# Edge attention: one maximum over two slots of spread scores in place of one for each slot

## What was changed

`max_of_slot(k)` becomes `max_of_slots(k)`: it waits for the spreads of slots k and k + 1, reads both banks in one reduction of 128 x 1024 elements and writes the 4 x 2 maxima. It then counts two slots as taken at once. It is called for k = 0, where slot 0 alone was taken, and for k = 2, where slot 3 was taken. TensorE's program is unchanged.

```diff
-            def max_of_slot(k):
+            def max_of_slots(k):
                 def work(g, j, r):
-                    dve.wait_ge(S.spread, SLOTS * g + k + 1)
-                    nc.vector.tensor_reduce(slot_best[:, j, :, k], spread_ps[:, k % 2, :, :], AX.X, ALU.max
-                                            ).then_inc(S.slot_maxed, 1)
+                    dve.wait_ge(S.spread, SLOTS * g + k + 2)
+                    nc.vector.tensor_reduce(slot_best[:, j, :, k:k + 2].rearrange("p h k -> p k h"), spread_ps[:], AX.X, ALU.max
+                                            ).then_inc(S.slot_maxed, 2)
                 return work
...
-            pipeline(dve, NG, [(1, score_edges), (0, max_of_slot(0)), (-2, load_tile("total")), (-1, lower), (0, max_of_slot(1)),
-                               (2, leak), (0, max_of_slot(2)), (0, load_tile("best")), (-2, accumulate),
-                               (0, max_of_slot(3)), (4, prepare), (0, raise_best)], unroll=B)
+            pipeline(dve, NG, [(1, score_edges), (0, max_of_slots(0)), (-2, load_tile("total")), (-1, lower),
+                               (2, leak), (0, load_tile("best")), (-2, accumulate),
+                               (0, max_of_slots(2)), (4, prepare), (0, raise_best)], unroll=B)
```

## What the kernel has to compute

```python
xl = (x @ Wl).reshape(n, H, D)          # n = 1250, H = 4, D = 64
xr = (x @ Wr).reshape(n, H, D)
msg = xl[src] + xr[dst]
act = jnp.where(msg > 0, msg, NEG_SLOPE * msg)
e = jnp.einsum('ehd,hd->eh', act, att)
m = jax.ops.segment_max(e, dst, num_segments=n)
p = jnp.exp(e - m[dst])
denom = jax.ops.segment_sum(p, dst, num_segments=n)
alpha = p / (denom[dst] + 1e-16)
out = jax.ops.segment_sum(alpha[..., None] * xl[src], dst, num_segments=n)
```

## The kernel as it stood

| | before |
|---|---|
| median of 3 runs, us | 1832.44 (1832.16 to 1838.05) |
| profiled execution: its own time, us | 1827.89 |
| profiled execution: span, us | 1825.4 |
| granted TensorE clock, mean of the span | 0.942 |
| busy: TensorE / VectorE / ScalarE / GpSimd | 83% / 65% / 31% / 37% |
| first and last start of the maximum (L1461), us | 1094.5, 1572.4 |
| maxima (L1461): number, busy us | 200, 136.6 |

### Its profile

One profiled execution on the slowest core, in us unless ns is written; L12 is line 12 of the kernel. 1 busy time (PEld: TensorE's weight loads), 2 busy tenths in 40 slices (PEclk: granted clock), 3 DMA queues, 4 the chain that ended last, 5 costly groups with the idle time before them and its releaser, 6 DMA issues. The chain is left out here.

```text
span 1825.4 us, 24810 instructions
## 1 busy us (share of the span) xinstructions
PE 1522.9 (83%) x6797; PEld 905.9 (50%) x6847; DVE 1180.6 (65%) x3023; ACT 558.9 (31%) x1605; POOL 670.6 (37%) x824
## 2 busy tenths in 40 slices
PE   1579898999955999999966748989888989679997
PEld 0244476545542444444435635656555656345554
DVE  8669899599560111111116839988888888479895
ACT  3585420011111000000002116666666666311110
POOL 4000000111012566666304357777767776000000
PEclk9999999999957999999997979999999999789999
DMA  8000000321128666666122112111222133200001
GB/s 322 1 1 0 1 1 1 139 64 36 37 74 316 209 224 212 208 209 212 32 80 88 52 58 58 57 56 56 49 52 52 58 50 44 110 9 12 35 23 43
DMA packets 61209, 152.58 MB, mean 84 GB/s; under 512 B 15737, under 2 KB 26992, under 8 KB 60982
## 3 DMA queue, kind: packets, MB, share of 16 engines
q0 software_dynamic: 22960, 58.07, 11.9%
q1 hardware_dynamic: 23718, 71.25, 10.7%
q10 hardware_dynamic: 14432, 22.16, 3.6%
HBM read 116.83 MB, written 34.43 MB: 83 GB/s over the span
## 5 line engine op out<-in xcount | busy, mean ns | idle before, releaser
L1103 PE MATMUL hidden_ps<-ixing_and_expert_weights,token_turned 128*128 x544 | 237.8, 596 | 0.2
L1426 POOL DMA_INDIRECT left_of_edge<-left_rows,gather_index x200 | 192.6, 963 | 86.6 <-issue 47.2
L1062 POOL DMA_INDIRECT edge_rows<-edge_row,source_i x160 | 189.0, 1181 | 48.8 <-issue 48.8
L1529 ACT ACTIVATE edge_value<-left_of_edge,edge_value 128x64 f32<-128x64 f32 x800 | 195.8, 336 | 0.1
L1177 DVE TENSOR_TENSOR expert_hidden<-hidden_ps,expert_bias 128x512 f32<-128x512 f32 x17 | 11.8, 691 | 258.9 <-PE hidden_ps L1103 258.9
L1103 PEld LDWEIGHTS hidden_ps<-ixing_and_expert_weights,token_turned 128*128 128x128 f32 x544 | 102.7, 191 | 123.5 <-issue 123.5
L610 PE MATMUL chunk_fields<-high_one_hot,low_one_hot 125*128 125x440 f32 x320 | 127.8, 558 | 21.2 <-ACT high_one_hot L542 19.6
L901 PE MATMUL node_product<-mix,ixing_and_expert_weights 128*128 128x512 f32 x320 | 138.9, 593 | 1.9 <-PEq L99 1.9
L1461 DVE TENSOR_REDUCE slot_best<-score_spread_ps 128x4 f32<-128x512 f32 x200 | 136.6, 684 | 4.5 <-PE score_spread_ps L1586 4.3
L1432 POOL TENSOR_TENSOR weighted_message<-leaky_message,att_rows 128x1024 f32<-128x1024 f32 x50 | 117.5, 2350 | 16.1 <-DVE leaky_message L1469 14.7
L1601 PE MATMUL message_ps<-left_of_edge,ident 128*128 128x256 f32 x400 | 122.8, 390 | 0.0
(11 more groups left out here) (347 smaller groups left out, 2611.1 us busy)
## 6 DMA issues: line engine op xcount, KB each, us to landing
ixing_and_expert_weights<-in_L_ffn_w SPq DMA_DIRECT2D x8, 4096.0 KB, 16.4
expert_weight<-in_L_ffn_w POOLq DMA_DIRECT2D x8, 2048.0 KB, 8.9
token_rows<-zeros SPq DMA_DIRECT2D x17, 512.0 KB, 7.4
slot_token<-token_rows ACTq DMA_DIRECT2D x17, 512.0 KB, 3.6
expert_rows<-expert_result ACTq DMA_DIRECT2D x17, 512.0 KB, 2.7
x_nodes<-in_x SPq DMA_DIRECT2D x9, 512.0 KB, 8.5
out<-x_nodes SPq DMA_DIRECT2D x9, 512.0 KB
expert_bias<-in_L_ffn_b SPq DMA_DIRECT2D x8, 512.0 KB, 17.4
```

Source lines behind the costliest of these rows:

```text
L1062: pool.indirect_dma_start(out=edge_rows, in_=c.edge_row[:, j, :], in_offset=None, out_offset=bass.IndirectOffsetOnAxis(ap=c.edge_address[: ...
L1103: ins = pe.matmul(hidden_ps[:, j, cols], token_turned[:, j, k, :], weight1[:, buffer, k, cols], start=(k == 0), stop=(k == KT - 1))
L1426: pool.indirect_dma_start(out=left[:, j, k, :], out_offset=None, in_=left_rows, in_offset=bass.IndirectOffsetOnAxis(ap=index[:, j, k:k + 1 ...
L1529: ins = nc.scalar.mul(value[:, j % B2, k, h, 0:HW], left[:, j, k, h * HW:(h + 1) * HW], value[:, j % B2, k, h, HW:HW1])
```

## On the chip

The kernel now needs 4.3% more time.

The change made the kernel slower: 1912.64 us (median of 4 runs, 1902.42 to 1918.91) against 1832.3 us (1830.55 to 1838.05), a ratio of 1.0427 with a 95% interval of 1.0376 to 1.0479.

A forecast was written before the change was run, and what follows sets the result against it. A loop of waits between TensorE and VectorE was taken to set the pace. About 1.75 us of waits a group, less perhaps 0.15 from the clock, gave 1.6 us x 50 = 80 us on 1832.4: 1912 us, between 1888 and 1932.

The forecast's parts named there:

- 1.75 us of waits: Attention loop, each group: three lengthenings on the loop, 0.75, 0.5 and 0.5 us, from joint reading and freeing of two buffers.
- the clock: TensorE, busy a smaller share, may be granted more than 0.93 to 0.97, giving back perhaps 0.15 us a group.
- a loop of waits between TensorE and VectorE: Attention loop, 9.6 us for each of 50 groups: waits between the two set the pace, no engine is full.
- The other way out: TensorE's idle 1.3 us a group absorbs the later buffers, VectorE's 0.3 us counts in full: near 1817 us; chance of faster 0.03.
- the later release of the bank: Spread of slot 2 waits for the whole first maximum, 1.2 us in place of 0.68: 0.5 us a group.
- the longer last maximum: Last maximum, on the loop after the accumulation, grows from 0.68 to 1.2 us: another 0.5 us a group.
- member building: Four VectorE instructions after the last maximum, taken at their mean of 4 x 433 ns in the loop's 9.4 us.
- the first maximum that waits for slot 1: Start of the group's first maximum: waits for slot 1's spread, ending near 1316.2 instead of starting at 1315.43: 0.75 us later.
- the second pair: Merged maximum of slots 2 and 3, the last one on the loop: 0.68 to 1.2 us, 0.5 us a group.
- the gain of the merging: VectorE: one reduction of 1024 elements takes 1213 ns, two of 512 take 2 x 684; 0.15 us saved twice a group.

## Looking back

### Why the prediction of 1912 us came out right, and where its sum was wrong

The time, 1912.6 us, was met almost exactly, and the main mechanism was the right one, but so close a hit was luck: errors in the sum cancelled. Forecast for each group were 1.75 us of waits less 0.15 given back by the clock. Measured were 1.88 us of waits, less 0.68 given back by instructions of VectorE that the forecast had left as they were, plus 0.23 from groups below full clock and at the turns of VectorE's unrolled loop.

A usual group, in what follows, is one at full clock, away from the turns of VectorE's unrolled loop.

**The main cause: the first two banks are freed together, and late.** TensorE's spread of slot 2 needs the bank of slot 0. The merged maximum starts only when slot 1 has been spread too, and frees the bank 1.2 us later; TensorE, which works its list in order, waits 1.39 us in every usual group, where it did not wait before, and the sum product, the accumulation, the raising of the best and the next group's spreads all come after it. With the wide instruction split again into two narrow ones at the same place, but with the joint wait and release kept, the kernel took 1920.2 us; with the same two instructions waiting for and releasing one bank each, 1850.9 us: 69 us less, of the 88 us that the joint form lost. With the merged instruction kept and one more bank, so that slot 2 need not wait, it took 1848.9 us. With only the first pair merged it took 1912.8 us, with only the second 1838.4. Not all of that loss is the wait itself: with the first pair alone 28 us lie in the longer usual group and some 50 in groups where TensorE ran below full clock and at the turns of the loop.

**Right: this is a loop of waits between TensorE and VectorE, and not an engine's busy time.** VectorE did 30 us less work in an execution that took 75 us more. The other way out, that TensorE's idle time (13 of 100 us from 1200 to 1300 us) would absorb the waits, did not come: in front of slot 2's spread a usual group of before had no idle time at all.

**Right in a usual group:** 0.5 us was forecast for the later release of the bank, measured 0.52; 0.5 us for the longer last maximum between accumulation and member building, measured 0.53; 0.75 us for the first maximum that waits for slot 1, measured 0.83. Their sum, 1.88 us, is near the forecast 1.75.

**Missed: member building,** the four VectorE instructions that mark in which node each edge ends. It was carried over at its mean of four times 433 ns. It fell to 296 ns (0.55 us a group, 0.68 in the two groups compared), because GpSimd's product of messages and attention weights (2.35 us) now mostly starts and ends before it: in the group of before the product began 1.49 us ahead of member building and ran into it, in the group after 3.39 us ahead. The four took under 0.9 us in 43 of 46 groups after the change and in 17 of 46 before. So a usual group grew by 1.20 us, not by 1.6 to 1.75. The Trainium skill, page "SBUF — State Buffer", section "Who interferes with whom", says that VectorE's `tensor_scalar` can take a port pair that it shares with GpSimd, and that whoever comes second is blocked until the other's instruction ends. The trace agrees: a single building instruction took 268 ns at the shortest and 2422 at the longest, where the product takes 2350.

**Missed, with the wrong sign: the clock.** A TensorE with more idle time was to be granted more clock and give back 0.15 us a group. The granted clock of the whole span went from 0.942 to 0.931 instead, and the groups below full clock from 12 to 18 of 49. The full clock is the 2.4 GHz level, the lower one 1.2 GHz. No row gave the size of that term, and over the whole span no kernel with more waits than before had the higher clock: with only the first pair merged it was 0.912. At full clock the sum product takes 2.02 us, at the lower one up to 3.8, and it lies on the loop. The mean group grew by 1.43 us where the usual one grew by 1.20: 0.23 us x 49 = 11 us come from groups at the lower clock and at the turns of the unrolled loop. Why the clock was lower in more groups was not tested. The Trainium skill, page "TensorE: Matmul & The Clock Gate", section "HAM oscillation — how this bites in real kernels", describes a matmul loop that waits for its data at each step, is throttled again at each of these waits and starts cold. The trace agrees at the turns of VectorE's loop, where TensorE waited 3.01 to 3.45 us before the change and 3.65 to 4.50 after it and the sum product behind took 3.35 to 3.83 us each time. Not so at the waits of 1.39 us after the change: behind most of them (31 of the 43 that have a sum product behind them) it took its full-clock 2.02 us.

**Mis-sized: the second pair.** Its 0.5 us a group, 25 us of the sum, is real in a usual group but nearly worthless in the total: merged alone the second pair cost 7 us (1838.4 against 1831.3), beside the first none that the spread of the runs would show. Alone it moves member building partly out of GpSimd's product (328 ns an instruction for 433); beside the first, the kernel without it had more groups below full clock (29 against 18 of 49) and took the same time. In the profiled executions, 75 us apart where the medians are 80, the forecast 1.6 us for each of 50 groups was thus 1.2 us x 49 = 59 us at the pace of usual groups, 11 us more in the other groups, and 5 us outside the distances compared.

**A small miss: the gain of the merging.** The forecast took 0.15 us saved a maximum from the durations, 2 x 684 - 1213 ns. Durations overlap: from start to the next start two narrow ones take 2 x 0.60 us and a wide one 1.14, a gain of some 0.06. With the wide instructions split at the same places the median was 7.6 us higher for 100 of them, 0.08 us each, but the executions of the two kernels overlap, so that figure is rough.

### What to carry to other kernels

Two buffers handed over and freed one by one let a producer run while the consumer works; one instruction that reads both turns them into a single buffer, and the wait it makes can cost many times what the merging saves (here 69 us against some 8). Before merging, look at what the producer does right after the second buffer: if it is a write into the first, and more of the loop hangs behind it, merge only with a further buffer. Add up a loop start to start, stretch by stretch, and ask of each instruction whose duration varies what it collides with, for its place in time moves with the change.

### What the runs showed of the hardware that was not expected

- TensorE's granted clock fell with only short waits in front: with the first pair alone merged, groups at 0.72 and 0.86 followed groups at full clock although no wait from 1404 to 1446 us was longer than 1.4 us. What it depends on was not tested.
- A third bank for the spread scores under the unchanged single maxima made the kernel faster than before, 1816.5 us for 1832.0 (ratio 0.9936, 0.9909 to 0.9962). TensorE's waits of 3.01 to 3.45 us behind VectorE's pauses of some 3 us, after which the sum product ran at half clock (3.44 us for 2.02), are gone from slot 2's spread; in four places that of slot 3 waited 0.99 to 1.55 us. Sum products of 3.3 us or more fell from 11 to 4 of 50.
- The four instructions of member building, 1.40 us before from the first to what follows them (mean of 45 groups), took 0.82 after the change, and about 0.79 wherever GpSimd's product did not run at the same time.
